# A selective-scan mixer and a mixture of experts: chunk 0's conv on VectorE and its later pieces among the first decays; the last out projection, the router and the last stores taken apart and reordered

**Profiler page.** How to read it: one execution, slowest core, us unless ns; L and a number is a source line. 1 busy time by engine, 2 the same in 40 slices (tenths; PEclk the granted TensorE clock), 3 DMA queues, 4 the chain that set the end, 5 groups by cost and what they waited for, 6 DMA issues and landing times. The chain is left out here.

```text
span 5125.6 us, 73809 instructions
## 1 busy us (share of the span) xinstructions
PE 4743.5 (93%) x25011; PEld 3928.1 (77%) x25011; DVE 3896.7 (76%) x3682; ACT 3578.0 (70%) x7283; POOL 3394.4 (66%) x3845
## 2 busy tenths in 40 slices
PE   7899999999999999999999999998699999999999
PEld 5777777777777777777777777777588888888887
DVE  4999999999999999999999999999732222222221
ACT  7888888988888898888889888988422222222222
POOL 6999999999999999999999999999410000000000
PEclk8999999999999999999999999999799999999999
DMA  2111111111112111111211111111220101010110
GB/s 95 50 55 56 62 60 55 56 57 56 54 59 65 54 54 59 55 56 58 62 55 56 54 59 55 56 63 50 85 74 25 50 25 50 25 50 25 40 35 17
DMA packets 139310, 272.50 MB, mean 53 GB/s; under 512 B 12561, under 2 KB 46225, under 8 KB 138546
## 3 DMA queue, kind: packets, MB, share of 16 engines
q1 hardware_dynamic: 138936, 267.77, 16.3%
HBM read 216.86 MB, written 50.86 MB: 52 GB/s over the span
## 5 line engine op out<-in xcount | busy, mean ns | idle before, releaser
L361 POOL TENSOR_TENSOR dbh<-du,b_rep 128x1020 f32<-128x1020 f32 x1024 | 2415.2, 2359 | 63.0 <-PE h_tok L548 54.2
L1238 DVE TENSOR_TENSOR_SCAN dbh<-da,dbh 128x1024 f32<-128x1024 f32 x1024 | 2319.3, 2277 | 15.2 <-POOL dbh L364 7.8
L967 ACT ACTIVATE da<-delta,neg_a 128x255 f32<-128x255 f32 x4096 | 1702.8, 468 | 264.3 <-DVE dbh L1238 261.1
L548 PE MATMUL h_tok<-ident,dbh 128*128 128x128 f32 x8192 | 1170.7, 283 | 298.3 <-DVE y_t L1249 275.1
L548 PEld LDWEIGHTS h_tok<-ident,dbh 128*128 128x128 f32 x8192 | 941.9, 144 | 570.6 <-DVE dbh L1238 401.0
L1249 DVE SCALAR_TENSOR_TENSOR y_t<-h_tok,c_tok,y_t 128x512 f32<-128x512 f32 x1664 | 1151.7, 733 | 31.2 <-PE h_tok L548 31.1
L511 PE MATMUL ring<-xn,w_big 128*128 128x256 f32 x4096 | 1031.6, 396 | 8.1 <-ACT xn L869 4.4
L1598 DVE SCALAR_TENSOR_TENSOR g_lo<-g,wf,g_hi 128x512 fp32r<-128x512 f32 x256 | 194.3, 759 | 1068.4 <-ACT g_hi L1559 1068.4
L1555 ACT ACTIVATE g<-h_ps,early 128x512 f32<-128x512 f32 x256 | 176.3, 688 | 1014.4 <-PE h_ps L1503 1014.4
L511 PEld LDWEIGHTS ring<-xn,w_big 128*128 128x128 f32 x4096 | 785.0, 200 | 125.1 <-ACT delta L951 16.0
L325 POOL TENSOR_TENSOR cv<-cv,taps 128x512 f32<-128x512 f32 x384 | 491.3, 1280 | 51.1 <-ACT taps L897 38.9
(11 more groups left out here) (124 smaller groups left out, 5177.4 us busy)
## 6 DMA issues: line engine op xcount, KB each, us to landing
b_rep<-b_scr SPq DMA_DIRECT2D x512, 256.0 KB, 3.2
x_t<-in_x SPq DMA_DIRECT2D x32, 512.0 KB, 4.6
x<-in_x SPq DMA_DIRECT2D x32, 512.0 KB, 4.6
x_scr<-x SPq DMA_DIRECT2D x32, 512.0 KB, 4.2
tn_scr<-d SPq DMA_DIRECT2D x32, 512.0 KB, 4.3
tn<-tn_scr SPq DMA_DIRECT2D x32, 512.0 KB, 6.7
x2t<-x_scr SPq DMA_DIRECT2D x32, 512.0 KB, 5.4
out<-x2t SPq DMA_DIRECT2D x16, 1024.0 KB, 5.1
```

The costliest lines, as they stand in the source:

```text
L361: pool.tensor_tensor(slot[:, :, 1:T], du[:, half, :, 1:T], rep, ALU.mult)
L548: mm = pe.transpose(h_tok[:, ts, d * P:d * P + P], dbh[:, unit % HS, d, ts * P:ts * P + P], ident[:, :])
L967: last = act.activation(da[:, unit % DS, d, 1:T], delta[:, k % 2, HT * half + d, 1:T], ACT.Exp, scale=neg_a[:, HT * half + d, n:n + 1])
L1238: dve.tensor_tensor_scan(h, da[:, unit % DS].rearrange("p a t -> p (a t)"), h, 0.0, ALU.mult, ALU.add).then_inc(h_ready, 1)
```

**Timings so far.**

| what | value |
|---|---|
| median of three runs | 5119.6 us (5119.27 to 5131.42) |
| the profiled execution's own time | 5127.43 us |
| its span in the profile | 5125.6 us |
| mean granted clock of TensorE | 0.972 of full speed |
| TensorE busy (PE) | 4743.5 us, 93% |
| VectorE busy (DVE) | 3896.7 us, 76% |
| ScalarE busy (ACT) | 3578.0 us, 70% |
| GpSimd busy (POOL) | 3394.4 us, 66% |

**Computes.**

```python
def _mamba_layer(x, ...):
    xn = layernorm(x) * ln_w + ln_b
    xin, z = split(xn @ in_proj_w.T)                  # 2 x 1024 channels
    xs = silu(causal_conv4(xin, conv_w) + conv_b)     # depthwise, 4 taps
    dt, Bm, Cm = split(xs @ x_proj_w.T)               # 32, 16, 16
    delta = softplus(dt @ dt_proj_w.T + dt_proj_b)
    # for every token and each of 16 states:
    #   h = exp(delta * A) * h + delta * u * B;  y = sum(h * C) + D * u
    y = selective_scan(xs, delta, A, Bm, Cm, D_skip)
    return (y * silu(z)) @ out_proj_w.T

def _ffn(t, ...):
    probs = softmax(t.mean(tokens) @ router_w.T)      # once per image
    w = top-2 of probs, normalised, times fixed mixes of the experts
    w = where(w > 1e-6, w, 0)
    return sum_e w[e] * (gelu(t @ W1[e] + b1[e]) @ W2[e] + b2[e])

x = x + _mamba_layer(ln_c(x), ...)
t = tokens(x);  t = t + _ffn(ln_t(t), ...)
```

**Modification.** At the start, chunk 0's conv is made by VectorE in 24 operations instead of by ScalarE's taps and GpSimd's adds, and the second half of chunk 0's softplus, its last z tiles and the norm of chunk 1 are placed between the first decays. At the end of the mixer, half of the out projection's first two tiles and the mean of squares of chunk 30 are placed among the last scans, and the last two groups of y are turned back into the scan's own PSUM tile `da`. In the experts, hidden tiles of the first chunk are placed between the router's steps, and the split of the first tokens is put inside them. The last projection signals each of its four tiles, and four stores replace the last one. The diff is cut; left out are declarations, renamed helpers, loop ends and the loads and waits that go with it.

```diff
-RING_FIRST = ((0, MEAN1), (0, VAR1), (0, XIN0), (0, XIN1), (0, XIN2), (0, XIN3), (0, Z01), (1, MEAN1), (0, Z23),
-              (0, X_PROJ), (0, DT0), (0, DT1), (0, TURN_C), (0, Z45), (1, VAR1), (0, DT2), (0, DT3), (0, Z67),
+RING_FIRST = ((0, MEAN1), (0, VAR1), (0, XIN0), (0, XIN1), (0, XIN2), (0, XIN3), (0, Z01), (0, Z23), (0, X_PROJ),
+              (0, DT0), (0, DT1), (0, TURN_C), (1, MEAN1), (0, Z45), (1, VAR1), (0, Z67), (0, DT2), (0, DT3),
               (1, XIN0), (1, XIN1), (1, XIN2), (1, XIN3), (1, Z01), (2, MEAN1), (1, Z23), (1, X_PROJ), (1, DT0),
               (1, DT1), (0, TB0), (1, TURN_C), (0, TB1), (1, Z45), (2, VAR1), (1, DT2), (1, DT3), (1, Z67))
...
-                pool.wait_ge(tap_made, step + 1)
+                pool.wait_ge(tap_made, step + 1 - 12)
...
             keep_tail(0)
-            add_tap(0, 0, 0)
-            add_tap(0, 0, 1)
...
-            add_tap(0, 3, 2)
...
-                if unit == 2:
+                if unit == 6:
                     make_du(0, 1)
-                elif unit == 4:
                     make_carry(0, 1)
...
-                dst = begin(c, TB_GROUP[j])
+                late = c == CHUNKS - 1 and half == 1
+                if late:
+                    pe.wait_ge(h_ready, CHUNKS * UNITS)
+                    dst = da[:, pair, 0:2, :].rearrange("p a t -> p (a t)")
+                else:
+                    dst = begin(c, TB_GROUP[j])
...
-                mm.then_inc(ring_mm, 1)
+                mm.then_inc(last_turned if late else ring_mm, 1)
 
             def out_tile(c, m, part):
 
                 j = OUT01 if m < 2 else OUT23
+                late = c == CHUNKS - 1
                 dst = begin(c, j) if m % 2 == 0 and part == 0 else ring[:, bank(c, j), :]
-                pe.wait_ge(*was_read(c, TB_GROUP[part]))
+                if late and part >= 2:
+                    pe.wait_ge(last_gated, part - 1)
+                else:
+                    pe.wait_ge(*was_read(c, TB_GROUP[part]))
                 if part == 0:
                     pe.wait_ge(xres_in, (c + 1) * 16)
-                    pe.matmul(dst[:, (m % 2) * T:(m % 2) * T + T], ident[:, :], x2[:, m, :], start=True, stop=False)
+                    pe.matmul(dst[:, (m % 2) * T:(m % 2) * T + T], ident[:, :], x2[:, m, :],
...
-                                   zs[:, c % 2, d, :], start=False, stop=d == DT - 1)
+                                   zs[:, c % 2, d, :], start=False, stop=d == DT - 1 and (not late or m % 2 == 1))
...
-            token_mean(1, MEAN1, x_t)
             in_tile(0, 10, 0)
             in_tile(0, 10, 1)
             in_tile(0, 11, 0)
+            in_tile(0, 11, 1)
             pe.wait_ge(wrest_in, 48)
             x_proj(0, 0)
-            in_tile(0, 11, 1)
             x_proj(0, 1)
             dt_pair(0, 0)
             dt_pair(0, 1)
             turn_c(0)
+            token_mean(1, MEAN1, x_t)
             in_tile(0, 12, 0)
             in_tile(0, 12, 1)
             in_tile(0, 13, 0)
             in_tile(0, 13, 1)
-            token_mean(1, VAR1, sq)
-            dt_pair(0, 2)
-            dt_pair(0, 3)
-            in_tile(0, 14, 0)
-            in_tile(0, 14, 1)
-            in_tile(0, 15, 0)
-            in_tile(0, 15, 1)
 
             for unit in range(UNITS):
                 turn_h(0, unit)
-                if unit == 2:
+                if unit == 0:
+                    token_mean(1, VAR1, sq)
+                    in_tile(0, 14, 0)
+                    in_tile(0, 14, 1)
+                    in_tile(0, 15, 0)
+                    in_tile(0, 15, 1)
+                elif unit == 1:
+                    dt_pair(0, 2)
+                    dt_pair(0, 3)
+                elif unit == 3:
                     in_tile(1, 0, 0)
                     in_tile(1, 0, 1)
-                elif unit == 3:
                     in_tile(1, 1, 0)
                     in_tile(1, 1, 1)
...
                     elif unit == 31:
-                        if finish:
+                        if k < CHUNKS - 1:
                             token_mean(k - 1, VAR2, sq2)
+                    if k == CHUNKS - 1:
+                        if unit == 28:
+                            token_mean(k - 1, VAR2, sq2)
+                        elif unit == 29:
+                            out_tile(k, 0, 0)
+                            out_tile(k, 0, 1)
+                        elif unit == 30:
+                            out_tile(k, 1, 0)
+                            out_tile(k, 1, 1)
+
+            turn_back(CHUNKS - 1, 2)
+            turn_back(CHUNKS - 1, 3)
+            for m in (2, 3):
+                out_tile(CHUNKS - 1, m, 0)
+                out_tile(CHUNKS - 1, m, 1)
+            for m in range(KT):
+                out_tile(CHUNKS - 1, m, 2)
+                out_tile(CHUNKS - 1, m, 3)
+            token_mean(CHUNKS - 1, MEAN2, x2)
+            token_mean(CHUNKS - 1, VAR2, sq2)
 
...
             take_xin(0, 0)
-            make_tap(0, 0, 0)
-            make_tap(0, 0, 1)
-            make_tap(0, 0, 2)
             take_xin(0, 1)
-            make_tap(0, 1, 0)
...
-            make_tap(0, 3, 0)
-            make_tap(0, 3, 1)
             take_z(0, 0)
-            make_tap(0, 3, 2)
             silu_u(0)
             take_z(0, 1)
-            square1(1)
             take_xd(0)
             soft(0, 0)
             take_c(0)
-            take_z(0, 2)
-            rstd1(1)
-            soft(0, 1)
 
             for unit in range(UNITS):
                 decay(0, unit)
-                if unit == 1:
+                if unit == 0:
+                    take_z(0, 2)
+                    square1(1)
+                elif unit == 1:
+                    rstd1(1)
                     take_z(0, 3)
                 elif unit == 2:
                     first_y(0, 0, 0)
+                    affine(1)
                 elif unit == 3:
-                    affine(1)
+                    soft(0, 1)
                 elif unit == 5:
                     take_xin(1, 0)
...
+                    if unit == 30 and k == CHUNKS - 1:
+                        rstd2(k - 1)
+
+            first_y(CHUNKS - 1, 1, 2)
+            take_x2(CHUNKS - 1, 0)
+            take_x2(CHUNKS - 1, 1)
+            square2(CHUNKS - 1)
+            rstd2(CHUNKS - 1)
...
+                z = zs[:, c % 2, 2 * j:2 * j + 2, :].rearrange("p a t -> p (a t)")
+                if c == CHUNKS - 1 and j >= 2:
+                    dve.wait_ge(last_turned, j - 1)
+                    dve.tensor_tensor(z, z, da[:, j - 2, 0:2, :].rearrange("p a t -> p (a t)"),
+                                      ALU.mult).then_inc(last_gated, 1)
+                    return
...
+            def conv_first(q):
+                dve.wait_ge(*was_read(0, IN_GROUP[q]))
+                for j in range(TAPS - 1):
+                    ge(dve, conv_step, 3 * q + j if j else 0)
+                    for d in (2 * q, 2 * q + 1):
+                        last = dve.scalar_tensor_tensor(cv[:, d, :], xin[:, d, j:j + T],
+                                                        vec[:, V_CW + d * TAPS + j:V_CW + d * TAPS + j + 1], cv[:, d, :],
+                                                        ALU.mult, ALU.add)
+                    last.then_inc(conv_step, 1)
+
             centre1(0)
             scale1(0)
+            for q in range(4):
+                conv_first(q)
             centre1(1)
-            scale1(1)
 
             for unit in range(UNITS):
                 scan(0, unit)
                 if unit >= LAG and (unit - LAG) % STATES not in BEGIN:
                     add_y(0, unit - LAG)
-                if unit == 20:
+                if unit == 1:
+                    scale1(1)
+                elif unit == 20:
...
+            add_y(CHUNKS - 1, UNITS - 1)
+            scale2(CHUNKS - 2)
+            gate(CHUNKS - 1, 2)
+            gate(CHUNKS - 1, 3)
+            centre2(CHUNKS - 1)
+            scale2(CHUNKS - 1)
...
-            store(1, last, 1)
+            for m in range(KT):
+                sp.wait_ge(acc_read, last * KT + m + 1)
+                sp.dma_start(chunk_of(out, 1, last)[:, m, :], x2t[:, 1, m, :]).then_inc(out_stored[1], 16)
...
-            return g[0:rows, 0, 16 * i:16 * i + cols]
+            at = R_COLS - R_EARLY + 16 * i
+            return r_late[0:rows, at:at + cols]
...
-                    pe.wait_ge(tok_split, (c + 1) * KT)
+                    pe.wait_ge(tok_split if c else tok_hi, (c + 1) * KT)
...
+                    if c == 0 and f == 0 and i == 2 * KT:
+                        pe.wait_ge(tok_split, KT)
                     mm = pe.matmul(h_ps[:, f % 4, :], w[:, kt, cols], t[:, parity, kt, :], start=i == 0,
                                    stop=i == len(terms) - 1)
                 mm.then_inc(h_mm, 1)
...
+                    if c == last and f == FT - 1:
+                        mm.then_inc(last_mm, 1)
+                if c < last or f < FT - 1:
+                    mm.then_inc(o_mm, 1)
...
+            def first_chunk():
```

(99 more changed lines are left out.)

22 lines of the change are left out of this document (3 added, 19 removed).

**Predicted.** The prediction took the chain at four places outside the steady chunks to decide, not the busiest engine. It subtracted the four gains: 5119.6 - 6 - 6 - 2 - 3 = about 5102 us, range 5092 to 5111.

**After the run.** About level: a run takes 0.23% less time than it did.

| | before | with the change |
|---|---|---|
| median of 20 runs | 5119.85 us (5109.28 to 5131.42) | 5109.9 us (5100.15 to 5117.51) |
| ratio to before | | 0.9977, 95% interval 0.9971 to 0.9983 |
| the profiled execution's own time, span | 5127.43, 5125.6 us | 5107.24, 5105.5 us |

The kernel became 0.23% faster: 11.8 us by the ratio (8.7 to 14.8), 10 by the medians.

The account below looks back on a forecast made before the run.

Parts of the forecast that it names:

- the start: Before the first scans: conv on VectorE ends near 38.5 us, fifth scan 6 us earlier; deferred pieces gain nothing by themselves.
- the last out projection: End of the mixer: token mean off the path, 3.6 us of tiles into the scans, 1 to 2 back; gain 6 us.
- the router: Experts' start: three hidden tiles move ahead of the first project, but the token split delays the router's steps; gain 2 us.
- the end: Kernel's end: 2.73 us of drains go under the last matmuls and the last store becomes four; gain 3 us.
- the forecast's worst case: Start gives nothing, out tiles delay the last scans by their saving, router's chain 4 us longer, end gains 3: 5121 us.

**Why the prediction was right about the direction, the out projection and the stores, and wrong about the router.**

The forecast was 5102 us, 17 less than before, as a sum of four: 6 from the start, 6 from the last out projection, 2 from the router, 3 from the end. Measured were 11.8 us less (8.7 to 14.8), or 0.23%. The outcome that it held likeliest, more than 0.3% faster (0.57), did not come; this is the one that it gave 0.39. The main cause of the gain is the end of the mixer: from the last scan to the barrier the kernel takes 33.3 us in all eight profiles that have this part of the change, instead of 41.0 in both before, 7.7 less. The last stores give 4.0 and the start 3.4 (mean of three profiles against two); the router's new order gives nothing on average. No run put the out projection or the stores back alone: their gains are read from these stretches, which repeat within 0.15 us.

**The last out projection: right, and sized too small.** The forecast took a token mean of 3.62 us off the path and 3.6 us of out tiles into the scans, and gave back 1 to 2 us for a delay of the last turn. Counted from the start of the last scan, the out tiles that stand behind it now begin after 9.1 us instead of 12.5, and take 11.4 us instead of 15.7: 3.4 and 4.3 us. The 3.4 are more than 3.62 less 1 to 2. The last turn of h does start late as forecast, 1.1 us behind the end of the last scan instead of 0.1, but it takes 1.04 us instead of 1.97, at a granted clock of 1.00 instead of 0.50, so the last weighted sum ends 3.2 us behind the last scan instead of 2.8. The forecast did not count on this clock; that part is luck. The 4.3 are more than 3.6 since the products that add the residual moved along with the two half tiles, 0.43 us for each. The out tiles among the last scans put the last one off by at most 0.15 us (3.65 us behind the one before it instead of 3.50). So the stretch gave 7.7 and not 6.

**The start: the order of things right, the conv's gain sized too large.** The step said that the conv on VectorE ends near 38.5 us, and that pieces moved among the first decays gain nothing by themselves, so that the fifth scan comes 6 us earlier. (It names two z copies among these pieces; only one moved, as the other stood behind the second decay before as well.) The conv began earlier than forecast, at 26.9 us, but took 10.8 us of work (0.45 for an operation, not 0.34) and 2.4 us of waits for ScalarE's copies of its inputs, and ended at 40.1. The activation behind it starts at 41.1, as ScalarE is loading that function's table until then; before, it started at 46.0, as soon as the conv had ended. So 4.9 us are gained there. The fifth scan came 3.9 to 4.8 us earlier in three profiles of the changed kernel, and chunk 1 3.4 (178.5 us on average against 181.9). That the moved pieces gain nothing was tested: with the conv on VectorE and all other pieces back ahead of the first decay, the first scan comes 9.4 us later than with the change, the fifth at 77.2 us (76.5 with the old router order as well) against 76.6 to 77.5 in the changed kernel, and chunk 1 starts at 176.3 and 176.6 us against 177.9 to 178.8 in five of six profiles with the deferral and 181.4 in the sixth. So the conv without the deferral gains 5.4 us by chunk 1, close to the 6. The deferral moved the first scan and not the fifth: ScalarE's extra work and its 4.09 us wait for a z tile stand between the decays, and the scans wait for these. That it costs the 2 us by which chunk 1 is later with it is not shown. In the three profiles at 178.7 and 178.8, the two scans from the 25th of chunk 0 on take 12.7 to 12.8 us together; they take 11.1 both with the pieces put back and in the two at 177.9 and 178.0, and 11.1 and 12.5 in the two profiles of before. In the two at 177.9 and 178.0 the conv begins 0.7 to 0.9 us later.

**The router: the step that failed.** It said that hidden tiles ahead of the router's end gain 2 us, although the token split lengthens the router's steps. From the barrier to the seventh hidden tile the old order took 50.25 us in four profiles; the new one 48.2, 48.6, 51.8 and 53.9 in four profiles with the same code behind the barrier, 50.6 on average, so 0.4 lost instead of 2 gained. (Its count was off as well: two hidden tiles stood ahead of the first project before the change, and four do with it.) Two things were left out. First, there was little to overlap: the first hidden tile starts only 7.2 to 9.1 us behind the barrier, because the first tokens are on the way for 5.7 to 7.6 us and must then be copied; the old order's router was through after 8.8 us, and its 40 small products started after 9.1. So TensorE's long work starts at most 2 us earlier, and the router's result now comes 15.3 to 16.4 us behind the barrier, 6.5 to 7.6 later, where the forecast's worst case had 4. Second, what the work costs there goes with TensorE's clock. From that start to the seventh hidden tile the old order took 41.2 us at a mean granted clock of 0.84 to 0.85, the new one 40.1 and 40.2 us in the two profiles at 0.91, and 44.5 and 44.8 in the two at 0.79 and 0.82. After the wait for tokens it is granted half (0.50, 1.2 GHz); in the profile with 53.9 it rises to 0.91, falls to 0.66 and again to 0.50, and the 40 small products take 6.7 us, in the one with 48.6 it stays at 0.98 and 1.00 for 8 us, and they take 4.6. The Trainium skill's page "TensorE: Matmul & The Clock Gate" (section "HAM oscillation — how this bites in real kernels") describes the like: matmuls that follow a wait for a DMA start at the lower clock again, once for each such wait. This trace agrees in that it has 0.50 behind the 8.71 us wait for the tokens; but it had 0.50 at the start of that wait too, behind 5.57 us without a matmul ahead of the barrier. With 14 unneeded matmuls in that wait the small products took 4.6 us and the seventh hidden tile came after 48.3 us, as in the best profile without them. This does not prove the cause, since two of four without them came as low, and the clock was down again (0.57) over the first hidden tile. What makes it rise and fall at other places in the same code stays open.

**The end: right.** The drains go under the last matmuls and the store becomes four; from TensorE's end to the end of the span it took 3.35 us instead of 7.39, so 4.0, not 3.

**Where the sum went.** The three parts give 15.1 us (7.7, 4.0 and 3.4), the router takes 0.4 back on average, and the time shows 11.8 with an interval up to 14.8. The rest of 2.9 us may be noise, or lie in the chunks between, whose code was hardly altered: chunk 1's first scan to the last scan took 3470.7 to 3485.5 us in eight profiles with the whole change or a part of it, 3480.8 and 3481.5 in two long executions before. In the first pair of profiles they were 8.7 us shorter with the change, and made 20 us out of it. Whether the chunks are longer or shorter on average with the change is open; the runs do not settle it.

The range, 5092 to 5111, held the time, 1.1 us from its upper end. Of the 17 us, the router missed 2.4 and the start 2.6, the out projection and the end gave 2.7 more than forecast, and the chunks between, or noise, are the rest; that misses of both signs met is luck.

**What to carry to other kernels.**

Put an operation on an idle engine when the chain waits for it, and measure the gain where the pipeline runs evenly again (here chunk 1), not at the first unit: moving other work behind the first unit only moved the wait. Work that can be taken from a last, undisturbed tail into the loop ahead of it, and stores that follow each tile, gave gains that repeated within 0.15 us. Before one puts TensorE's work into a gap, one looks up when its data land in that gap (here the first tokens, 5.4 to 7.6 us behind the barrier), and one compares stretches of several profiles, since one pair of profiles showed 20 us where the times show 12.

**What the runs showed that was not expected.**

The unaltered chunks come in few lengths, between 110.5 and 113.9 us, and the same few come again in every profile. Stretches from the first scan of one chunk to that of the next, changed kernel (columns: stretch, its length in us, busy us and number of instructions of TensorE's matmuls, TensorE's weight loads, VectorE, ScalarE and GpSimd, then TensorE's mean granted clock, DMA share, GB/s):

```profile
1299.21:1410.67 111.46, 102.23 (x583) 84.69 (x582) 111.27 (x101) 99.40 (x211) 105.22 (x120) 0.97 0.19 58
1410.67:1522.13 111.46, 101.95 (x597) 84.83 (x595) 111.32 (x100) 100.37 (x213) 105.58 (x121) 1.00 0.17 58
1634.33:1745.94 111.61, 102.38 (x575) 84.48 (x574) 111.35 (x100) 99.24 (x210) 104.54 (x120) 0.96 0.17 57
1745.94:1859.73 113.79, 105.11 (x605) 87.37 (x603) 111.51 (x99) 100.63 (x212) 105.41 (x117) 0.98 0.19 59
```

and before:

```profile
1305.28:1416.89 111.61, 102.39 (x575) 84.63 (x574) 111.35 (x100) 99.17 (x210) 104.90 (x120) 0.96 0.17 58
1416.89:1529.87 112.98, 103.41 (x605) 86.31 (x603) 111.41 (x99) 100.88 (x213) 105.64 (x121) 1.00 0.18 57
1641.37:1754.75 113.38, 103.98 (x588) 86.06 (x587) 111.46 (x100) 100.28 (x211) 105.45 (x120) 0.97 0.18 57
```

VectorE is busy for 111.3 to 111.5 us in all of these rows; a longer chunk is one in which it idles for 1.5 to 2.3 us. A chunk of 111.61 us had 0.96 in both kernels, and at a clock of 1.00 chunks of 111.46 and of 112.98 us were seen. So the mean of the clock is not what makes a chunk short; it seems to matter where in a chunk the clock falls. That is a reading of rows, not tested. The sequence of lengths differs from profile to profile, and the sum with it. The page "TensorE: Matmul & The Clock Gate" of the Trainium skill (section "What's actually happening") says that the gate has two levels, 1.2 and 2.4 GHz, and that the point at which it switches varies from run to run; the records here hold 0.50 and 1.00 alone, with means between them only over longer stretches, and the same code behind the same barrier got nearly its full clock 12 us behind it in two profiles, kept it for 8 us in one, and lost it after 4 in the other.
